# Adding the attention mask on VectorE instead of TensorE, and the maxima as biases of the exponentials

## What was changed

PE no longer writes the mask; the first scores in each bank start the accumulation. DVE adds the mask (f32, broadcast over 8 heads) on the way from PSUM to SBUF, takes the maxima from SBUF, and multiplies them by -SCALE. ACT makes each head's exponentials by themselves, with that head's negated maximum as the bias: sixteen instructions of 128 columns per sample instead of two of 1,024. In attention 0 the floor of the maxima and the multiplication are one instruction, and the exponential of `e0` takes them without a scale.

```diff
@@ score (PE)
                 wait(pe, S["pT_ready"], 2 * M(b) - 1 + pair)
-                for g in (2 * pair, 2 * pair + 1):
-                    pe.matmul(ps[:, g, :], ident_b[:, :], bc(additive[:, :], 4, 1), start=True, stop=True)
                 for j in range(4):
                     for g in (2 * pair, 2 * pair + 1):
                         rows = slice(32 * g, 32 * g + 32)
                         last = pe.matmul(ps[:, g, j * P:(j + 1) * P], qm[rows, s, j % 2, j // 2, :],
-                                         kT[rows, s, j // 2 % KEY_TILES[a], :], start=False, stop=True, skip_group_check=True)
+                                         kT[rows, s, j // 2 % KEY_TILES[a], :], start=(j == 0), stop=True,
+                                         skip_group_check=True)
@@ exponentiate (ACT)
-                cols = exps[:, half * 8 * P:(half + 1) * 8 * P]
-                act.activation(cols, cols, ACT.Exp, scale=SCALE).then_inc(S["ex_ready"], 1)
+                for i in range(8 * half, 8 * half + 8):
+                    ins = act.activation(exps[:, i * P:(i + 1) * P], exps[:, i * P:(i + 1) * P], ACT.Exp,
+                                         bias=nm[:, b % 2, i:i + 1], scale=SCALE)
+                ins.then_inc(S["ex_ready"], 1)
...
-                                       nm[:, s, :].rearrange("q (g t p) -> q g t p", t=2, g=4), ACT.Exp, scale=-SCALE)\
+                                       nm[:, s, :].rearrange("q (g t p) -> q g t p", t=2, g=4), ACT.Exp)\
@@ attention_dve (DVE)
+            additive = am_f[:, :] if a == 3 else constant("causal")
...
+                        masked = exps[:, half * 8 * P:(half + 1) * 8 * P].rearrange("p (i n) -> p i n", n=P)
                         dve.wait_ge(S["s_done"], n)
-                        dve.tensor_reduce(most, scores, AX.X, ALU.max).then_inc(S["max_done"], 1)
+                        dve.tensor_tensor(masked, scores, bc(additive, 8, 1), ALU.add).then_inc(S["masked"], 1)
+                        dve.wait_ge(S["masked"], n)
+                        dve.tensor_reduce(most, masked, AX.X, ALU.max).then_inc(S["max_done"], 1)
                         dve.wait_ge(S["max_done"], n)
                         if a == 0:
-                            dve.tensor_scalar(most, most, floor[:, :], None, ALU.max).then_inc(S["nm_ready"], 1)
-                            dve.wait_ge(S["nm_ready"], 2 * b + half + 1)
-                        dve.tensor_tensor(exps[:, half * 8 * P:(half + 1) * 8 * P].rearrange("p (i n) -> p i n", n=P),
-                                          scores, bc(most, P, 2), ALU.subtract).then_inc(S["less_ready"], 1)
+                            dve.tensor_scalar(most, most, floor[:, :], -SCALE, ALU.max, ALU.mult).then_inc(S["less_ready"], 1)
+                        else:
+                            dve.tensor_scalar(most, most, -SCALE, None, ALU.mult).then_inc(S["less_ready"], 1)
```

More of the change, by code:

```diff
@@ L232, in flamingo_program @@
             bn_done mv_ready veps_ready rstd_ready xn_ready bias_added x_added
-            xT_done xT_ready qk_done v_done q_ready k_ready v_ready s_done max_done nm_ready hi_ready nm_hl_ready
+            xT_done xT_ready qk_done v_done q_ready k_ready v_ready s_done masked max_done nm_ready hi_ready nm_hl_ready
             less_ready ex_ready t_done pT_ready hT_ready h_turned p_ready e0_ready o_done rec_ready mix_ready on_ready oT_done oT_ready
@@ L569, in attention_pe @@
             st = 2 * a
-            additive = given_q if a == 3 else causal_q
             def N(m):
```

## What the kernel has to compute

```python
# per sample: 128 positions, width 256, 16 heads of 16
q, k, v = heads(layernorm(x) @ Wq), heads(ctx @ Wk), heads(ctx @ Wv)
scores = q @ k.T / sqrt(16)                    # 16 x 128 x 128
# attention 0: scores * key_mask * causal      (masked scores count as 0)
# attention 1: where(causal, scores, -inf)     (one key head for all)
# attention 3: where(attn_mask == 0, -inf, scores)
x = x + tanh(gate) * (softmax(scores) @ v) @ Wo
...
x = x + tanh(gate) * feed_forward(layernorm(x))
```

## Baseline

| what | value |
| --- | --- |
| time, median of 3 | 801.65 us (799.58 to 801.65) |
| the profiled execution | 800.78 us; span of its slowest core 799.0 us |
| busy over the span | PE 651.6 us (82%), DVE 420.5 (53%), ACT 275.8 (35%) |
| chain that ended last, by engine | PE 48%, DMA 17%, issue 15%, DVE 10%, ACT 7% |
| one sample, attention 0 (second half's mask to the next, 60.42 to 72.05 us) | 11.63 us |
| one sample, attention 1 (first mask to the next, 208.55 to 218.37 us) | 9.82 us |
| one sample, attention 3 (first mask to the next, 555.91 to 567.09 us) | 11.18 us |
| PE, DVE, ACT busy in 200 to 220 us (attention 1) | 18.81, 15.79, 11.35 us of 20 |
| DVE per half: maxima (L798), subtraction (L803) | 1.220 us, 1.224 us, 48 of each |
| ACT: 128x128 copy out of PSUM (L1388, 500 to 600 us) | 0.278 us |

### Its profile

How to read it: one execution, slowest core, us unless ns; L and a number is a source line. 1 busy time by engine, 2 the same in 40 slices (tenths; PEclk the granted TensorE clock), 3 DMA queues, 4 the chain that set the end, 5 groups by cost and what they waited for, 6 DMA issues and landing times.

```text
span 799.0 us, 16051 instructions; the slowest of 8 cores (782.2 to 799.0 us)
## 1 busy us (share of the span) xinstructions
PE 651.6 (82%) x6466; PEld 462.7 (58%) x6474; DVE 420.5 (53%) x981; ACT 275.8 (35%) x517; POOL 200.4 (25%) x307
## 2 busy tenths in 40 slices
PE   2999986999996899889999866799985895665665
PEld 2787763577774476777877544677763542222223
DVE  2579876558786410566777568456674141111112
ACT  1254451235552313354545211346652231111110
POOL 2001112311773302243334123011002432111111
PEclk9699997569998799999999979899997698557677
DMA  8940000000011000000000059000001999999981
GB/s 254 328 163 1 2 1 0 1 1 2 1 37 71 1 0 1 1 2 2 3 2 3 3 177 328 23 2 1 2 2 62 283 319 352 348 346 344 349 304 58
DMA packets 11608, 83.47 MB, mean 104 GB/s; under 512 B 3328, under 2 KB 4608, under 8 KB 6784
## 3 DMA queue, kind: packets, MB, share of 16 engines
q1 hardware_dynamic: 7952, 80.88, 30.2%
q0 software_dynamic: 2560, 1.06, 0.5%
q10 hardware_dynamic: 1024, 0.53, 0.2%
HBM read 79.82 MB, written 1.05 MB: 101 GB/s over the span
## 4 chain that ended last, share of the span: by engine, by line
PE 48%; DMA 17%; issue 15%; DVE 10%; ACT 7%; POOL 3%; SPq 1%; another core or an unknown queue 0%; DVEq 0%; POOLq 0%; ACTq 0%
DMA weights_early<-in_experts 9%; DMA expert_slot<-in_experts 6%; PE ps L628 4%; PE ps L592 4%; PE ps L1498 4%; PE ps L932 4%; PE ps L1509 3%; PE ps L636 3%; PE ps L960 2%; PE ps L624 2%; ACT wide L1053 2%; PE ps L878 2%; PE ps L1730 2%; PE ps L1711 2%; PE ps L646 2%
## 5 line engine op out<-in xcount | busy, mean ns | idle before, releaser
L288 POOL TENSOR_TENSOR veps<-mv,const 128x1 f32<-128x1 f32 x64 | 15.1, 236 | 326.0 <-DVE mv L283 325.1
L798 DVE TENSOR_REDUCE nm<-ps 128x8 f32<-128x1024 f32 x48 | 58.5, 1220 | 30.1 <-PE ps L628 29.7
L1812 DVE COPY o_part<-ps 128x256 f32<-128x256 f32 x32 | 13.6, 424 | 115.4 <-PE ps L1730 115.4
L628 PEld LDWEIGHTS ps<-kT,qm 32*128 32x128 f32 x768 | 50.1, 199 | 21.8 <-issue 21.8
L1679 POOL DMA_DIRECT2D o_all<-o_part x64 | 32.1, 506 | 122.2 <-DVE o_part L1812 122.2
L628 PE MATMUL ps<-kT,qm 32*128 32x128 f32 x768 | 59.8, 297 | 0.0
L803 DVE TENSOR_TENSOR probs<-ps,nm 128x1024 f32<-128x1024 f32 x48 | 58.8, 1224 | 1.7
L636 PE MATMUL ps<-const,probs 128*128 128x128 f32 x384 | 52.8, 284 | 3.8 <-ACT probs L721 3.7
L721 ACT ACTIVATE probs<-probs 128x1024 f32<-128x1024 f32 x48 | 49.6, 1057 | 15.2 <-DVE probs L803 15.2
L636 PEld LDWEIGHTS ps<-const,probs 128*128 128x128 f32 x384 | 45.9, 147 | 7.7 <-ACT probs L721 6.1
L772 ACT COPY probs<-ps 128x1024 f32<-128x1024 f32 x48 | 47.5, 1029 | 6.3 <-PE ps L636 5.8
(11 more groups left out here) (253 smaller groups left out, 1412.1 us busy)
## 6 DMA issues: line engine op xcount, KB each, us to landing
weights_early<-in_experts SPq DMA_DIRECT2D x12, 2048.0 KB, 28.1
expert_slot<-in_experts SPq DMA_DIRECT2D x8, 2048.0 KB, 40.4
wide<-in_experts SPq DMA_DIRECT2D x3, 2048.0 KB, 33.7
weights_mid<-in_experts SPq DMA_DIRECT2D x3, 2048.0 KB, 36.8
after_slot<-in_experts SPq DMA_DIRECT2D x3, 2048.0 KB, 40.6
groups_slot<-in_experts SPq DMA_DIRECT2D x3, 2048.0 KB, 44.3
weights_early<-in_weights SPq DMA_DIRECT2D x1, 2377.5 KB, 28.4
weights_early<-in_weights SPq DMA_DIRECT2D x1, 2180.0 KB, 20.4
```

Source lines behind the costliest of these rows:

```text
L628: last = pe.matmul(ps[:, g, j * P:(j + 1) * P], qm[rows, s, j % 2, j // 2, :], kT[rows, s, j // 2 % KEY_TILES[a], :], start=False, stop=Tr ...
L798: dve.tensor_reduce(most, scores, AX.X, ALU.max).then_inc(S["max_done"], 1)
```

## A guess before measuring

PE and ACT in a ring were taken to bound the last attention, and to be about level in the second. The attentions' 10, 9.6 and 5 us, together 24.6, delay later stages equally: 826 us, range 812 to 843.

## Timing with the edit

Run time went up by 8.0%.

The changed kernel takes 865.11 us (median of 4 runs, 862.89 to 865.51) beside 800.71 us before: a ratio of 1.0799, 95% interval 1.0761 to 1.0836, 64.4 us slower.

The account below looks back on a forecast made before the run.

Parts of the forecast that it names:

- the ring: Plain attentions: a sample's step runs through PE and ACT and back, 11.18 us from start to start in the last.
- ACT's addition: Between the heads and the copy that releases the scores: sixteen exponentials for two, 2.0 us more a sample.
- The price of one exponential: On ACT: 0.25 us each, from two key copies with a bias; 16 x 0.25 = 4.0 us against 2.01.
- net 1.25 us: Last attention: ACT's 2.0 us more less PE's relief, about 1.0 to 1.5 us a sample; 8 x 1.25 = 10.
- The slack of the first attention: First attention: its steps are longer and have some slack, so only 8 x 0.6 = 5 us.
- DVE adds nothing: On DVE: an addition replaces a subtraction, plus a small multiplication; ready before ACT's first eight exponentials end, so no cost.
- stall: Rival in the experiments: DVE's small multiplication waits for GpSimd, most of the 64 us with the slower clock behind it; no chance given.
- The clock: Third theory in the experiments, on PE: its pauses lower its clock, a share of the loss; no chance given.
- the other side: A faster kernel, about 780 us, if small exponentials follow each other after 0.15 us or less; chance of faster 0.07.

## Looking back

### Why the direction was right and the size was not

**The main cause.** The forecast was 826 us, 812 to 843. The kernel became 64.4 us slower (800.7 to 865.1 us), mainly because sixteen exponentials of 128 columns with a bias from memory take ACT 4.78 us a sample where two of 1,024 took 2.01, and ACT's part lies in the ring that starts the next sample's scores. With one long exponential per half and all else of the change kept (the maxima then not subtracted) the kernel took 810.6 us: 54.5 us came back. On the median core the loss is 56.1 us (spans of 794.65 and 850.75), of which that edit gave back 46.9.

**The ring, forecast rightly.** The prediction said that a sample's step runs from PE's scores through ACT back to PE, and that ACT's addition outweighs the 1.04 us that PE is spared. In the last attention the step went from 11.18 to 12.98 us, on a core at full clock, and to 10.58 us with long exponentials and the mask still on DVE.

**The price of one exponential, forecast too low.** The term was 16 x 0.25 us, from two key copies with a bias that read PSUM. The sixteen took 4.78 us, 0.30 each, so 2.77 us more a sample instead of 2.0. The key copies have a bias from memory too, so the bias is not what the estimate missed; why the exponentials, which read SBUF, followed each other more slowly stays open. Sixteen without a bias took 3.30 us and the kernel 830.8 us: the bias from memory costs 34.3 us of the loss, the number of instructions 20.2. The Trainium skill, ScalarE: Activation LUTs (What ACT_TABLE_LOAD costs), says that an operand given as a pointer adds about 93 ns to an activation. The medians of the two runs, 388 ns with the bias and 296 without, are 92 ns apart, which agrees with it. The net 1.25 us forecast for a step of the last attention was 1.80; 8 of them give 14 us instead of 10.

**The slack of the first attention, not there.** The forecast took 0.6 us for each of its steps, since they are longer. On core 2 at full clock the step that had taken 11.63 us took 71.90 - 58.49 = 13.41 (timeline), so 1.78 us, as much as in the last attention:

```profile
58.49 1.16 PE L625 MATMUL ps<-kT,qm 32*128 32x128 f32 x16
...
71.90 1.16 PE L625 MATMUL ps<-kT,qm 32*128 32x128 f32 x16
```

**"DVE adds nothing", wrong.** This step left out what an operation of DVE may wait for beside its inputs. In the second attention the multiplication of eight columns took 1.83 to 3.08 us five times on core 2, instead of 0.17, and ended each time within 0.05 us of an addition or subtraction of GpSimd that takes 4.5 us; together they are 11.0 us longer than five of 0.17. With the factor moved into the pass out of PSUM, and so no small multiplication in two attentions, the kernel took 848.5 us, 16.6 less, and beside the same operations of GpSimd the pass from PSUM and the minimum stayed at 1.22 us. The Trainium skill, SBUF — State Buffer (SBUF: two separate sides), says that GpSimd and some kinds of DVE operation share a pair of ports, which the one that starts first holds for its whole length while the other waits. That DVE's ends fall on GpSimd's agrees with it; no run here shows the ports themselves.

**The clock, left out.** The sum took PE's rows at full clock. PE now pauses for ACT twice a sample, and in the second attention the granted clock fell from 1.00 to 0.87 in a step without any stall and 0.78 in one with; eight transposes then took 1.88 us instead of 1.09. With transposes of the identity put into the pauses the kernel took 849.1 us, 16.0 less; the mean over all cores fell by 11.7 us (853.3 to 841.6). This share overlaps the other two, since both bring pauses, and must not be added to them: with long exponentials and no small multiplication together, 72.8 us came back, more than the whole loss, and the two alone gave 54.5 + 16.6 = 71.1.

**By stage.** The forecast was 5, 9.6 and 10 us for the three attentions. On the median core they grew by 12.8, 27.7 and 10.9 us; on core 7, the last to end, by 16.2, 29.9 and 16.4. The second, which has the stall as well and most of the low clock, was missed by most: a step of it on core 2 without a stall and at a granted clock of 1.00 took 11.55 us beside 9.82 before, its stalled ones up to 17.7. At 1.8 us in each of 24 steps the ring by itself would have cost 43 us instead of the 24.6 of the forecast (an estimate from the step of the last attention); the other 21 are then the stall and the clock.

**The way to the other side, closed.** The kernel was to end near 780 us if small exponentials followed each other after 0.15 us or less. They took 0.30 with the bias and 0.21 without. And even with long exponentials and no stall the time was 792.3 us, 7.4 below the before that ran beside it and not 25, although PE is spared 25 us. The last attention's step then took 10.23 us instead of 11.18, but the second attention on core 2 took 79.5 us as before (79.6): ACT's waits for DVE in it grew from 7.8 to 13.8 us.

### What to carry to other kernels

Before a long instruction is cut into many, price them by a row of the same engine with the same operands, and count a bias from memory by itself: here 1.48 of the 4.78 us of sixteen exponentials. In a ring through several engines what matters is the sum of the parts in it, not which engine is busiest; ACT was busy 35% of the span before, and still what was added to it lengthened the step. A tiny operation may be dear if it has to wait for a long one of another engine: look for long GpSimd work in the stage, and try to fold the small factor into a pass that reads PSUM, as here (16.6 us).

### What the runs showed of the hardware that was not expected

- A multiplication of 128x8 f32 from SBUF to SBUF on DVE waited until a 4.5 us addition of GpSimd had ended (232.51 + 3.08 = 235.59 against 235.56 us), while a reduction of 128x1024 from SBUF, 128 times the elements, ran beside the same addition in 1.22 us.
- The length of PE's pauses alone did not decide whether its clock fell. In the last attention on core 2 it paused for 0.92 us ahead of the scores and for 0.66 and 1.02 us ahead of the two groups of transposes in one step after another. Three such steps ran at a granted clock of 1.00; the next, with the same pauses, was at 0.89, and its second group took 1.74 us instead of 1.09 (by stretch, and timeline):

```profile
607.00:620.48 13.48, 11.80 (x113) 9.55 (x113) 7.15 (x14) 9.83 (x27) 1.44 (x3) 0.89 0.01 2
```

```profile
614.76 1.09 PE L634 MATMUL ps<-const,probs 128*128 128x128 f32 x8 [0.65 <-ACT probs L719]
...
617.10 1.74 PE L634 MATMUL ps<-const,probs 128*128 128x128 f32 x8 [1.02 <-ACT probs L719]
```

- In the second attention, too, a step with pauses of 1.17 and 1.02 us was at 0.87 and one with 1.17 and 1.03 us at 1.00, and on core 7 five steps of the last attention were at 0.88 and took 13.6 us instead of 13.0. What tells these apart stays open, and with it why cores that run the same program ended up to 17 us apart (846.0 to 863.3 us; before, 782.2 to 799.0).
